# The embedding attention's score bank read row by row for the maxima and, as its own transpose, key by key, with the maxima added onto it in place

**Profile.** The page is one execution under the profiler, slowest core; times in us unless marked ns, Lnnn a source line. Parts: engine busy times, 40 slices in busy tenths (PEclk is TensorE's granted clock), DMA queues, the critical chain, the costliest instruction groups (busy, mean ns, idle before and its releaser), DMA issues.

```text
span 1682.2 us, 33066 instructions
## 1 busy us (share of the span) xinstructions
PE 1470.0 (87%) x10193; PEld 1145.5 (68%) x10193; DVE 856.4 (51%) x2276; ACT 742.1 (44%) x1484; POOL 368.5 (22%) x1184
## 2 busy tenths in 40 slices
PE   4689898989898989898989999998989693999898
PEld 3467676768686767676777777777777472566565
DVE  3254656565656565656665656565656352121121
ACT  3445454555545454545454545464636240211211
POOL 3111122222222222222213132222222211011011
PEclk9799999999999999999999999999999875999999
DMA  5200000000000000000000000000000202222420
GB/s 148 78 1 8 7 14 6 13 6 11 6 7 6 8 6 8 6 8 6 8 6 14 0 14 0 14 0 14 0 14 0 61 2 87 71 75 70 141 73 1
DMA packets 39952, 42.83 MB, mean 25 GB/s; under 512 B 13781, under 2 KB 34769, under 8 KB 39920
## 3 DMA queue, kind: packets, MB, share of 16 engines
q1 hardware_dynamic: 34176, 30.69, 6.1%
q0 software_dynamic: 5744, 11.73, 2.6%
HBM read 30.95 MB, written 16.91 MB: 28 GB/s over the span
## 4 chain that ended last, share of the span: by engine, by line
PE 55%; issue 13%; DVE 11%; POOL 10%; DMA 4%; ACT 3%; POOLq 2%; SPq 1%; DVEq 0%; ACTq 0%
PE bank L1220 7%; PE bank L1005 7%; PE bank L1264 7%; PE bank L1120 7%; PE bank L1073 4%; PE bank L1088 4%; PE bank L1045 4%; PE bank L1024 3%; DMA scaled<-in_L_ffn_b_dram 3%; PE bank L1063 2%; DVE stats L735 2%; PE bank L998 2%; POOL corr L456 2%; POOL corr L455 2%; POOL corr L454 2%
## 5 line engine op out<-in xcount | busy, mean ns | idle before, releaser
L759 DVE TENSOR_REDUCE blockmax<-bank 128x2 f32<-128x512 f32 (+1 forms) x512 | 313.7, 622 | 221.9 <-PE bank L1045 118.5
L580 ACT ACTIVATE prob<-bank 128x512 f32<-128x512 f32 (+1 forms) x512 | 273.9, 542 | 302.3 <-PE bank L1073 150.5
L1045 PE MATMUL bank<-KS_tok,QS_tok 128*128 128x256 f32 x512 | 130.4, 345 | 55.1 <-DVE blockmax L759 54.4
L1045 PE MATMUL bank<-KS_att,QS_att 128*128 128x128 f32 (+1 forms) x512 | 145.6, 346 | 4.1 <-DVE blockmax L759 4.1
L1045 PEld LDWEIGHTS bank<-KS_tok,QS_tok 128*128 128x128 f32 x512 | 85.2, 205 | 88.6 <-DVE blockmax L759 70.3
L695 ACT ACTIVATE hid<-bank,mb_sb 128x512 f32<-128x512 f32 x64 | 44.0, 687 | 206.1 <-PE bank L1252 206.1
L1220 PE MATMUL bank<-feats,w_sb 128*128 128x256 f32 x512 | 127.9, 393 | 1.1 <-ACT feats L678 1.1
L572 ACT ACTIVATE negmaxT<-bank 4x256 fp32r<-4x256 f32 (+1 forms) x128 | 53.0, 414 | 169.5 <-PE bank L1053 169.5
L1024 PE MATMUL bank<-identr,xq_parts 128*128 128x128 f32 x800 | 105.4, 257 | 21.5 <-ACT xq_parts L619 11.5
L1066 PE MATMUL bank<-negmaxT,identr 128*128 128x512 f32 x256 | 121.3, 474 | 2.7 <-ACT negmaxT L572 0.4
L1120 PE MATMUL bank<-w_sb,hid 128*128 128x256 f32 x512 | 121.5, 381 | 1.0 <-issue 1.0
(11 more groups left out here) (198 smaller groups left out, 2749.1 us busy)
## 6 DMA issues: line engine op xcount, KB each, us to landing
w_sb<-in_L_ffn_W_dram SPq DMA_DIRECT2D x8, 1024.0 KB, 6.9
expert_slots<-h1b POOLq DMA_DIRECT2D x1, 4160.0 KB
xe<-expert_slots SPq DMA_DIRECT2D x8, 520.0 KB, 3.7
out_dram<-h2row SPq DMA_DIRECT2D x16, 256.0 KB, 2.2
feats<-in_L_ffn_W_dram SPq DMA_DIRECT2D x4, 1024.0 KB, 5.9
mw<-in_L_ffn_W_dram SPq DMA_DIRECT2D x4, 1024.0 KB, 8.7
w_sb<-in_L_tok_w_dram SPq DMA_DIRECT2D x2, 1024.0 KB, 10.7
scaled<-in_L_ffn_b_dram SPq DMA_DIRECT2D x8, 128.0 KB, 7.4
```

Source lines behind the costliest of these rows:

```text
L580: act.activation(prob[:, g % 2, r, a:], bank[2 + h % 2][:, a:], ACT.Exp, scale=SCALE).then_inc(probs, 1)
L759: dve.tensor_reduce(dst, src, AX_X, ALU.max).then_inc(maxed, 1)
L1045: ins = pe.matmul(tile[:, col:col + keys], QS[s][:, h // 2, t * P:(t + 1) * P], KS[s][:, h // 2, h % 2, 0:keys], start=True, stop=not causal)
```

**Old kernel.**

| what | value |
|---|---|
| median of three runs | 1680.88 us (1677.37 to 1681.17) |
| the profiled execution's own time | 1683.98 us |
| its span in the profile | 1682.2 us |
| PE busy, matmul (share) | 1470.0 us (87%) |
| PEld busy, weight load | 1145.5 us (68%) |
| DVE (VectorE) busy | 856.4 us (51%) |
| ACT (ScalarE) busy | 742.1 us (44%) |
| POOL (GpSimd) busy | 368.5 us (22%) |
| chain that ended last: PE, issue, DVE, POOL | 55%, 13%, 11%, 10% |
| PE idle before tok row scores (L1045) | 55.1 us, 54.4 of it waiting for DVE L759 |
| granted clock from 765 to 770 us | 0.66 (1.00 from 770 to 785 us) |

**Computes.**

```python
x = emb[V]
qh = x.reshape(B, S, num_heads, hd)
scores = jnp.einsum('bqhd,bkhd->bhqk', qh, qh) / jnp.sqrt(jnp.float32(hd))
attn = jax.nn.softmax(scores, axis=-1)
ctx = jnp.einsum('bhqk,bkhd->bqhd', attn, qh).reshape(B, S, D)
attn_out = ctx @ w_o
x1 = _layernorm(x + attn_out, gamma1, beta1)
ff = jax.nn.relu(x1 @ w1 + b1) @ w2 + b2
return _layernorm(x1 + ff, gamma2, beta2)
...
h = h + _L0_attn_ref(_layernorm(h, axis=-1), ...)
h = h + _L0_ffn_ref(_layernorm(h, axis=-1), ...)
```

**Patch.** The tok attention makes a head's scores once, into bank h % 4. VectorE takes the rows' negated maxima from there into a column of negtok, and for every two heads turns negtok in blocks of 32x32 (DVE transpose, 128x64); ScalarE rounds the result (negtokR). Then TensorE adds the negated maxima onto the same bank with four matmuls of 128 columns, one for each block of 32 query rows, each with its own weights, and the bank, being symmetric, is read as keys by queries. The transposes of four heads' maxima on TensorE and the tok copy of negmaxT go away. A pair of heads takes three slots: filled in slots 3p and 3p+1, rounded in 3p+2, biased and read in 3p+3 and 3p+4. The products with the values move to slots 9, 15, 21 and 27. The att attention computes as before, with its banks' waits adapted. Three small staging arrays of the token ids are laid into others, and one memset is added at the start.

```diff
 RING_SLOT = [*range(19), 20]
 TURNED_SLOT = [7, 8, 9, 10, 12, 13, 14, 15, 17, 18, 19, 20, 21, 22, 23, 24]
-VALUE_SLOT = [12, 17, 22, 27]
+SPREAD = [3 * (h // 2) + h % 2 for h in range(16)]
+FILL_SLOT, BIAS_SLOT, ROUND_SLOT = SPREAD, [n + 3 for n in SPREAD], [n + 1 for n in SPREAD[1::2]]
+VALUE_SLOT = {"tok": [9, 15, 21, 27], "att": [12, 17, 22, 27]}
...
+        negtok = sb("negtok", [P, T, 32])
+        negtokT = sb("negtokT", [P, 2, T, 32])
+        negtokR = sb("negtokR", [P, 2, T, 32], F32R)
...
@@ scalar @@
+                if s == "tok":
+                    if n in ROUND_SLOT:
+                        p = ROUND_SLOT.index(n)
+                        after(act, tok_negT, count(i, 0, H // 2, p + 1))
+                        act.activation(negtokR[:, p % 2], negtokT[:, p % 2], ACT.Copy).then_inc(tok_negR, 1)
+                    if n in BIAS_SLOT:
+                        h = BIAS_SLOT.index(n)
+                        g, r = h // 4, h % 4
+                        after(act, scores, run_count(s, i, H, h + 1))
+                        after(act, ctx_done, run_count(s, i, G, g - 1))
+                        act.activation(prob[:, g % 2, r, :], bank[h % 4], ACT.Exp, scale=SCALE).then_inc(probs, 1)
+                    copy_ctx(s, i, n)
+                    return
...
@@ vector @@
+                if s == "tok":
+                    if n in FILL_SLOT:
+                        h = FILL_SLOT.index(n)
+                        after(dve, tok_filled, count(i, 0, H, h + 1))
+                        dve.tensor_reduce(negtok[:, :, h], bank[h % 4].rearrange("p (t k) -> p t k", t=T), AX_X,
+                                          ALU.max, negate=True).then_inc(tok_maxed, 1)
+                        if h % 2:
+                            after(dve, tok_maxed, count(i, 0, H, h + 1))
+                            dve.transpose(negtokT[:, h // 2 % 2].rearrange("p t q -> p (t q)"),
+                                          negtok[:].rearrange("p t w -> p (t w)")).then_inc(tok_negT, 1)
+                    return
...
@@ tensor @@
+            def keys_of(s, h, a, b):
+                return KS[s][:, h // 2, h % 2, a:b]
+
+            def operands_ready(s, i, h):
+                for turn_of in (2 * (h // 4), 2 * (h // 4) + 1):
+                    turn_left(pe, s, i - 1 if s == "att" else i, 0, turn_of)
+
+            def score_rows(s, h, tile):
+                causal = s == "att"
+                for t in range(T):
+                    col, keys = (t * P, (t + 1) * P) if causal else (t * S, S)
+                    ins = pe.matmul(tile[:, col:col + keys], QS[s][:, h // 2, t * P:(t + 1) * P],
+                                    keys_of(s, h, 0, keys), start=causal or t == 0, stop=False,
+                                    skip_group_check=not causal)
+                    if causal:
+                        d = col + t * P
+                        ins = pe.matmul(tile[:, d:d + P], identb[:], maskq[:], start=False, stop=True)
+                return ins
+
             def core(s, i, n):
                 causal = s == "att"
-                seq = i - 1 if causal else i
+                if s == "tok":
+                    if n in BIAS_SLOT:
+                        h = BIAS_SLOT.index(n)
+                        p = h // 2
+                        tile = bank[h % 4].rearrange("p (k t a q) -> p k t a q", k=T, t=T, a=4)
+                        row = negtokR[:, p % 2].rearrange("p t (k q) -> p k t q", k=1).to_broadcast([P, T, T, 32])
+                        after(pe, tok_negR, count(i, 0, H // 2, p + 1))
+                        for a in range(4):
+                            ins = pe.matmul(tile[:, :, :, a, :], identr[:, 32 * a + h:32 * a + h + 1].to_broadcast([P, P]),
+                                            row, start=False, stop=(a == 3), skip_group_check=True)
+                        ins.then_inc(scores, 1)
+                    if n in FILL_SLOT:
+                        h = FILL_SLOT.index(n)
+                        if h >= 4:
+                            after(pe, probs, probs_count(s, i, h - 3))
+                        elif h == 0:
+                            after(pe, maxed, count(i, 1, H, 0))
+                        elif h == 1:
+                            after(pe, negT_ready, count(i, 1, G, 0))
+                        else:
+                            after(pe, probs, probs_count(s, i, h - 3))
+                        operands_ready(s, i, h)
+                        score_rows(s, h, bank[h % 4]).then_inc(tok_filled, 1)
+                    value(s, i, n)
+                    return
...
@@ tensor, ring of the second attention @@
-                    if before_kind == "S":
-                        after(pe, maxed, run_count(s, i, H, before_index + 1 - (H if place < 2 else 0)))
+                    if place < 2 and isinstance(i, int) and i == B:
+                        after(pe, maxed, count(i, 1, H, 0))
+                        after(pe, negT_ready, count(i, 1, G, 0))
+                    elif place < 2:
+                        after(pe, probs, probs_count(s, i, place - 3))
+                    elif before_kind == "S":
+                        after(pe, maxed, ring_count(s, i, H, before_index + 1))
                     else:
-                        after(pe, negT_ready, run_count(s, i, G, before_index + 1 - (G if place < 2 else 0)))
+                        after(pe, negT_ready, ring_count(s, i, G, before_index + 1))
```

More of the change, by code:

```diff
@@ L126, in lm_tower_kernel @@
         bo16 = sb("bo16", [P, D])
-        ids_i = sb("ids_i", [NT, P], I32)
-        ids_f = sb("ids_f", [NT, P])
-        ids_n = sb("ids_n", [NT, P])
         idx_all = sb("idx_all", [P, NT + T], I32)
@@ L164, in lm_tower_kernel @@
         h1b = sb("h1b", [P, T, D])
+        ids_i, ids_f, ids_n = resid[0:NT, 0, 0:P].bitcast(I32), h1[0:NT, 0, 0:P], h1[0:NT, 1, 0:P]
         empty = h1b[:].rearrange("p t d -> p (t d)")[:, 0:ROW]
@@ L215, in lm_tower_kernel @@
         pool_step = sem("pool_step")
+        tok_filled, tok_maxed = sem("tok_filled"), sem("tok_maxed")
+        tok_negT, tok_negR = sem("tok_negT"), sem("tok_negR")
         ring_filled = sem("ring_filled")
@@ L321, in run_count, with ring_count, probs_count @@
             return i * (2 * per) + ((-1 if s == "tok" else 0) * per + c)
+        def ring_count(s, i, per, c):
+            return count(i, 1, per, c)
+        def probs_count(s, i, c):
+            return run_count(s, i, H, c)
         def first_run(i, per, c):
@@ L345, in experts @@
                 body(E // 2 - 1, k, k == 0)
+        N_FIRST, N_CONST = 8, 10
         block = ctx.enter_context(nc.Block())
@@ L424, in _ @@
             pool.memset(CU[:], 0.0).then_inc(pool_const, 1)
-            pool.wait_ge(pool_const, 7)
+            pool.memset(negtok[:], 0.0).then_inc(pool_const, 1)
+            pool.wait_ge(pool_const, 8)
             pool.affine_select(out=half_rows[:], in_=half_rows[:], compare_op=ALU.is_ge, fill=0.0, base=0,
                                pattern=[[-32, 4]], channel_multiplier=1).then_inc(pool_const, 1)
-            pool.wait_ge(pool_const, 8)
+            pool.wait_ge(pool_const, 9)
             pool.affine_select(out=half_rows[:], in_=half_rows[:], compare_op=ALU.is_ge, fill=0.0, base=HD - 1,
@@ L497, in iteration @@
                                    ).then_inc(scattered, DMA)
-                    pool.wait_ge(vec_const, 10)
+                    pool.wait_ge(vec_const, N_CONST)
                 if att:
@@ L570, in core @@
                     width = S if s == "tok" else S + P
-                    after(act, ring_filled, run_count(s, i, NR, place + 1))
+                    after(act, ring_filled, ring_count(s, i, NR, place + 1))
                     act.activation(negmaxT[0:4, RING[place][1], 0:width], bank[place % 2][0:4, 0:width],
@@ L576, in core @@
                     g, r = h // 4, h % 4
-                    after(act, scores, run_count(s, i, H, h + 1))
+                    after(act, scores, probs_count(s, i, h + 1))
                     after(act, ctx_done, run_count(s, i, G, g - 1))
@@ L581, in core, with copy_ctx @@
                                    scale=SCALE).then_inc(probs, 1)
-                if n in VALUE_SLOT:
-                    g = VALUE_SLOT.index(n)
+                copy_ctx(s, i, n)
+            def copy_ctx(s, i, n):
+                if n in VALUE_SLOT[s]:
+                    g = VALUE_SLOT[s].index(n)
                     after(act, ctx_done, run_count(s, i, G, g + 1))
@@ L620, in repeat @@
                 ins.then_inc(who, 1)
-            act.wait_ge(vec_const, 8)
+            act.wait_ge(vec_const, N_FIRST)
             act.wait_ge(x_split, 1)
@@ L717, in _ @@
             dve.tensor_copy(idx_all[:, 0:NT], bank[7][:, 0:NT]).then_inc(ids_ready, 1)
-            dve.wait_ge(pool_const, 9)
+            dve.wait_ge(pool_const, 10)
             const(dve.tensor_reduce(headmask[:, 0:1], half_rows[:], AX_X, ALU.add))
@@ L752, in core @@
                     return
```

(29 more changed lines are left out.)

**Forecast.** TensorE was taken as nearly full except in the tok part, paced by the second norm's chain; 1.6 + 0.7 - 0.5, about 1.8 us in each of 15 iterations, 27 us; forecast 1706 us, 1672 to 1736 holding it 8 times in 10.

**Outcome.** Run time went up by 8.8%.

The changed kernel takes 1827.67 us (median of four runs, 1826.15 to 1828.46) against 1679.12 us for the kernel before in the same session: a ratio of 1.0878, 95% interval [1.0859, 1.0896]. It is 148.5 us slower; 1706 us was forecast, with 1736 as the upper end.

What follows compares the result with a forecast made beforehand.

Steps and rivals of the forecast that it cites:

- The pace of the tok part: Tok part: the second norm's chain sets the pace, 753.17 us to the transposes at 771.43, with TensorE waiting.
- The work of TensorE per head: Tok attention on TensorE: 0.47 us of bias and second scores goes, four narrow matmuls at 0.6 us come; about level.
- The norm's chain starts 1.6 us later: Slot 6 on VectorE: head 4's maxima go before the last y_added, delaying norm and projections some 1.6 us.
- the maxima of the last pair of heads only: Slot 24: TensorE waits for the last pair's maxima behind projection splits and first stacking, 0 to 1.5 us, summed as 0.7.
- Work done earlier in TensorE's idle time: TensorE, each iteration: work moved into its idle time shortens the rest by about 0.5 us.
- The other side: 128-column matmuls at 0.08 us and earlier exponentials: each iteration loses 1.5 us, time 1658 us; faster by over 0.3%: chance 0.23.
- The sum of 27 us: Whole kernel: about 1.8 us later in each of 15 iterations, 27 us.
- The 0.35 us for a head's scores: Head 4's fill and maxima before the norm: scores taken as 0.35 us, beside 0.6 us of bias and 0.69 of reduction.

**Why the prediction was wrong.**

The direction was right, the size was wrong by more than a factor of five: 27 us were forecast, 148.5 us were measured, outside the range.

The main cause is a wait that the forecast left out. TensorE adds a pair's bias only when that pair's maxima have been reduced, turned and rounded by two other engines, and this trip starts only behind the pair before it. It took 1.80 us with VectorE free and about 3.6 us behind the norm's statistics. TensorE stood still 123.8 us ahead of the bias matmuls, where the wait in the tok attention was 55.1 us before. With the bias waiting for its own head's maxima alone, and all the work still done, the kernel took 1753.36 us instead of 1827.67: 74.3 us, half of the loss, and more than any other single edit gave back.

What this wait costs comes mostly by way of the clock. The profiled span grew by 144.5 us, of which 71.4 us are TensorE standing still and 73.1 us its longer busy time, though its work stayed about level. With the wait for the trip taken out, its busy time fell by 68.8 us, nearly back to what it was before the change, while it stood still only 9.3 us less: the idle time gathered ahead of the normed rows (73.8 us instead of 43.8) and of the products with the values. The clock is also shown apart: with matmuls that nobody reads put into the gaps, and otherwise only one wait added, the kernel took 1777.17 us, 50.5 us less. The edits' gains overlap and must not be added.

Point by point:

- *The pace of the tok part is set by the second norm's chain.* True before the change. After it, two things set the pace there: the norm's chain and the trips of the maxima. The kernel before could bridge part of the chain, since its row scores ran up to six heads ahead in banks of their own and left the heads' second scores as work in store. Now each bank is held from fill to exponential. With the wait for the trip taken out, TensorE still waited 3.90 us for head 8's maxima and 3.39 us for the normed rows.
- *The work of TensorE per head stays level, with 0.6 us for the four narrow matmuls.* Right in the result; the term is the upper end of what was measured. At full clock the four took 0.39 to 0.59 us from start to start, and about 0.91 us at half clock. Bias and second scores were busy 230.8 us before, the narrow bias 210.4 us now. One wide matmul in place of the four, all else the same, made the kernel 52.7 us faster (1774.97 us).
- *The norm's chain starts 1.6 us later, and that is all it loses.* The start was 1.7 us later. With the last sum ahead of the norm (y_added) and its moments put back ahead of head 4's maxima on VectorE, the kernel took 1798.87 us, 28.8 us less. But the chain lost 1.1 us more ahead of h1, where VectorE had head 7's maxima to take first (GpSimd done at 845.97 us, h1's first step at 847.20), and 1.0 us at the normed rows, behind head 9's exponential on ScalarE (GpSimd done at 856.55, ScalarE began at 857.57). The transposes of the normed rows came 3.7 us later, not 1.6.
- *TensorE waits for the maxima of the last pair of heads only, for 0 to 1.5 us, entered as 0.7 us.* It waited 1.16 us there. The forecast worked out the trip for this one pair and put nothing in for the pairs before it, where TensorE waited 2.15 us (heads 4 and 5), 1.35 us (heads 6 and 7) and 2.82 us (heads 8 and 9): **this is the step that failed.**
- *Work done earlier in TensorE's idle time gives 0.5 us back.* This term stood on no row, and no run shows it. The runs show the other sign: the new order made more idle time than it filled, 71.4 us over the span.
- *The clock.* It had no term in the sum. In the kernel before, 0.72 over 6 us of the iteration already showed what a few waits close together do. In the changed kernel it was 0.52 for 14 us of an iteration and 0.79 and 0.68 for 16 more. The Trainium skill, "TensorE: Matmul & The Clock Gate", section "Part 1: The HAM clock gate", says that throttled is the default state and that activity releases it. The trace agrees, with 0.50 behind the gaps and 1.00 again behind dense work.
- *The other side: narrow matmuls at 0.08 us and earlier exponentials make it faster.* No row gave the 0.08 us. The matmuls came to 0.10 to 0.15 us each, and the kernel became slower.
- *The numbers.* The sum of 27 us on 1680.88 gives 1708 us, 2 us above the time that was forecast. The iteration was read as about 75 us; it lasted 82.2 us, which the sum does not use. The 0.35 us for a head's scores stands in none of the rows named with it; most of them took 0.23 or 0.34 us from start to start.

What stays open: how the 73 us that were left with the wait for the trip taken out divide between the narrow matmuls, the norm's chain and the clock. Its profile has 62.1 us more standing still than before the change and 4.3 us more busy time, which points to the norm's chain. But each edit was measured against the full change only, and no run took out the trip's wait and the late norm together, or gave the tok attention more banks.

**What to carry to other kernels.**

When two passes over a matrix are joined into one that is changed in place, count what the second pass was besides work: here it was TensorE's store of ready work while others were busy, and the banks of their own were the lookahead of the first pass. For each wait that the join creates, write down the whole trip (fill, reduce, turn, round, back) for every position in the schedule, not for the tightest one, and put it beside the work that TensorE has in between. Then price waits of one to three microseconds by the clock as well: here 16 products with the values took 1.94 us behind two such waits and 1.07 us elsewhere. And when an edit shrinks the wait ahead of one group, look at the sum of all waits: it may only have moved.

**What the runs showed of the hardware.**

Granted clock of the changed kernel in single stretches:

```profile
842.00:843.00 1.00, 1.00 (x5) 1.00 (x6) 0.00 (x0) 0.00 (x0) 0.55 (x3) 0.50 0.00 0
...
846.00:847.00 1.00, 0.27 (x2) 0.06 (x1) 0.69 (x1) 0.60 (x1) 0.00 (x0) 1.00 0.74 254
```

```profile
873.00:874.00 1.00, 1.00 (x8) 1.00 (x6) 0.38 (x3) 1.00 (x3) 0.20 (x2) 0.50 0.00 0
```

- Behind a wait of 2.15 us the granted clock stood at 0.50 of full, the 1.2 GHz level, from 842 us on, and was back at 1.00 by 846; behind waits of 1.35 and 2.82 us it was 0.50 again for most of the time from 849 to 862 (0.52 over 849 to 863). Behind 1.16 us of waiting at 871 us it fell to 0.50 within 2 us, though TensorE had been busy for all of the stretch from 863 to 870 us.
- Matmuls of bf16 zeros that nobody reads held the clock at 1.00 through the waits ahead of the bias matmuls, though not behind a wait of 2.44 us that they did not fill (0.50), and the whole kernel became 50.5 us faster for 5.9 us of such work an iteration.
- Four fp32r matmuls of 128 columns, each with its own weights, took 0.39 to 0.59 us from start to start at full clock, against 0.23 us for one of 512 columns behind matmuls of its own attention and up to 0.43 us behind a projection.
- VectorE's transpose of 128x64 fp32 in 32x32 blocks took 0.24 us, about a third of a reduction over 512 columns (0.69 us).
